# The second pass as one software pipeline over 64 mixing groups, with the steps of the next sequence laid between them

### Which function is being tuned?

```python
def _L1_attn_b_ref(x, w_qkv, w_o, log_p, log_a, w1, b1, w2, b2):    # H = 16 heads, D = 64, hidden 32
    qkv = jnp.dot(x, w_qkv).reshape(Bx, Lx, 3, H, D)
    ...
    q, k, v = (qkv[0], qkv[1], qkv[2])
    q = _apply_rope(q, cos, sin)
    k = _apply_rope(k, cos, sin)
    scores = jnp.einsum('bhid,bhjd->bhij', q, k) * scale
    dist = jnp.abs(pos[None, :] - pos[:, None])
    kerple = -p * jnp.log1p(a * dist[None])
    ...
    combined = jnp.concatenate([attn_t, kerple_t], axis=-1)         # 2 * H values for each (i, j)
    hdn = jax.nn.gelu(jnp.dot(combined, w1) + b1, approximate=False)
    refined = jnp.dot(hdn, w2) + b2
    ...
    scores = scores + kerple[None] + refined
    scores = jnp.where(causal[None, None], scores, -jnp.inf)
    weights = jax.nn.softmax(scores, axis=-1)
    out = jnp.einsum('bhij,bhjd->bhid', weights, v)
    return jnp.dot(out, w_o)

x = x + _L1_attn_b_ref(_layernorm(x, axis=-1), ...)
x = x + _L1_ffn_ref(_layernorm(x, axis=-1), ...)    # x @ W.T + b and a low-rank delta
```

### What was edited?

The layout of the first pass moves so that the second has room for the raw scores, the transposed weights and the mixed groups in tiles of their own; the first pass computes the same. In the second pass all 64 groups of a sequence form one loop. Between the gelu of group n and that of group n+1, each engine does a part of something else: the exponential of group n-4, transposes and copies, the scores of the next block, the weighted values of the block before, and in blocks 2 and 3 the normalisation and the q and k projections of the next sequence (its v projection and its block 0 scores come after the loop, and in a start section for the first sequence; after the last sequence the work for a next one is done on a spare copy). The projection weights come in pieces through a ring of four. The mixing keeps six banks, and all else takes turns in banks 0 and 1, through `use`. The transposed quarters of even key blocks are emptied by VectorE, those of odd ones by ScalarE. The diff is cut to its core.

```diff
@@ layout of the second pass
-        REGIONS = [v.rearrange("p a b -> p (a b)") for v in (S, FREG)]
+        QT, KT = t(8, T), t(8, T)
+        raw = t(E_HEADS, T)
+        probs_T = t(TT, P * E_HEADS).rearrange("p jb (i h) -> p jb i h", h=E_HEADS)
+        mixed_even, mixed_odd = t(3 * 4 * T), t(2 * 4 * T)
+        tr_in, tr_psum, xT_ready = both_sem("tr_in"), both_sem("tr_psum"), front_sem("xT_ready")
+        e_w = [mixing_sem(f"e_w{k}") for k in range(4)]
...
+        def emptied_by(ib, q, jb):
+            return "act" if jb % 2 else "dve"
+        def tp_count(ib, q):
+            return 4 * sum(range(1, ib + 1)) + (q + 1) * (ib + 1)
+        def raw_block(a):
+            return (a + 1) % TT
...
@@ TensorE
+            def use(uses, key, by):
+                uses.add(key, by)
+                if len(uses.uses) > 2:
+                    _, earlier_by, n = uses.table[uses.uses[-3]]
+                    pe.wait_ge(e_taken_act if earlier_by == "act" else e_taken_dve, n)
+                return uses.bank(key)
...
+            def transposed(ib, q, jbs):
+                for jb in jbs:
+                    if jb <= ib:
+                        to = use(body_uses, ("T", ib, q, jb), emptied_by(ib, q, jb))
+                        if jb == 0:
+                            pe.wait_ge(e_div, GROUPS * ib + 4 * q + 4)
+                            if q < 3:
+                                pe.wait_ge(e_zero, 3 * ib + q + 1)
+                        for g4 in range(4):
+                            ins = nc.tensor.transpose(to[:, P * g4:P * (g4 + 1)], mixed(ib, 4 * q + g4, P * jb, P * (jb + 1)), ident)
+                        ins.then_inc(e_tp, 1)
+            def attended(ib):
+                for by, sem_ in (("act", e_taken_act), ("dve", e_taken_dve)):
+                    emptied = [body_uses.emptied(("T", ib, 3, jb)) for jb in range(ib + 1) if emptied_by(ib, 3, jb) == by]
+                    if emptied:
+                        pe.wait_ge(sem_, max(emptied))
+                for j in range(2):
+                    to = use(body_uses, ("pv", ib, j), "act")
+                    for c in range(4 * j, 4 * j + 4):
+                        for a in range(2):
+                            o = to[64 * a:64 * a + E_HD, P * (c % 4):P * (c % 4 + 1)]
+                            for jb in range(ib + 1):
+                                ins = mm(o, V[:, jb, 2 * c + a, :], probs_T[:, jb, :, 2 * c + a], start=jb == 0, stop=jb == ib)
+                    ins.then_inc(e_pv, 1)
+            def output(ib):
+                to = use(body_uses, ("y", ib), "dve")
+                for c in range(8):
+                    if c % 4 == 0:
+                        pe.wait_ge(e_taken_act, body_uses.emptied(("pv", ib, c // 4)))
+                    ins = mm(to[:, 0:D], e_oT[:, P * c:P * (c + 1)], W["e_out"][:, D * c:D * (c + 1)], start=c == 0, stop=c == 7)
+                ins.then_inc(e_y, 1)
...
+            with pe.Fori(0, B) as b:
+                mix(0)
+                mix(1)
+                for ib in range(TT):
+                    for g in range(GROUPS):
+                        n = GROUPS * ib + g
+                        if n + 2 < TT * GROUPS:
+                            mix(n + 2)
+                        mix_back(n)
+                        if ib and g in (1, 2):
+                            transposed(ib - 1, 2, range(2 * g - 2, 2 * g))
+                        if ib == 2 and g == 2:
+                            features(body_uses, "x", 0)
+                        if ib and g in (3, 4):
+                            transposed(ib - 1, 3, range(2 * g - 6, 2 * g - 4))
+                        if ib and g == 5:
+                            attended(ib - 1)
+                        if ib and g == 7:
+                            output(ib - 1)
+                        if ib < 3 and 0 <= g - SCORES_FROM[ib] < 8:
+                            score(body_uses, ib, 2 * (g - SCORES_FROM[ib]))
+                            score(body_uses, ib, 2 * (g - SCORES_FROM[ib]) + 1)
+                        if g in (9, 10):
+                            transposed(ib, 0, range(2 * g - 18, 2 * g - 16))
+                        if ib == 2 and g >= 12:
+                            project(body_uses, g - 12)
+                        if ib == 3 and g < 12:
+                            project(body_uses, 4 + g)
+                        if g in (13, 14):
+                            transposed(ib, 1, range(2 * g - 26, 2 * g - 24))
+                for h in range(8):
+                    score(body_uses, 3, h)
+                transposed(3, 2, range(4))
+                for h in range(8, 16):
+                    score(body_uses, 3, h)
+                transposed(3, 3, range(4))
+                attended(3)
...
@@ SyncE
+            def sequence(b):
+                sp.wait_ge(e_copied, 1)
+                sp.dma_start(x_in, tokens(after_front[bass.ds(b + 1, 1)])).then_inc(x_loaded, 16)
+                for m in range(4):
+                    load_piece(m)
+                sp.wait_ge(e_taken_act, body_uses.emptied(("score", 0, 15)))
+                for q in range(4):
+                    into_mixing_layout(0, 1, q)
+                sp.wait_ge(e_taken_act, body_uses.emptied(("score", 1, 15)))
...
+                sp.dma_start(tokens(out[bass.ds(b, 1)]), X).then_inc(out_stored, 16)
+                end_of(4)
+            sp.sem_inc(out_stored, 1)
+            load_pair(0)
...
@@ ScalarE
-                for ib in range(TT):
-                    for g in range(GROUPS):
-                        n = GROUPS * ib + g
-                        act.wait_ge(e_hadd, n + 1)
-                        hid = e_hidden[:, n % 2, :, 0:width(ib, g)]
-                        A(hid, hid, ACT.Gelu).then_inc(e_gelu, 1)
-                    for g in range(GROUPS):
-                        if g % 4 == 0:
-                            act.wait_ge(e_nmx, 4 * ib + g // 4 + 1)
-                        f = mixed(ib, g, 0, width(ib, g))
-                        A(f, f, ACT.Exp, bias=negmx[:, g:g + 1], accum_out=e_sum[:, g:g + 1]).then_inc(e_exp, 1)
-                    for k in range(dve_copies(ib), 4 * (ib + 1)):
-                        gq, jb = k // (ib + 1), k % (ib + 1)
-                        act.wait_ge(e_tp, 4 * sum(range(1, ib + 1)) + k + 1)
-                        A(probs_T(ib)[:, jb, 32 * gq:32 * gq + 32, :].rearrange("p i h -> p (i h)"), PS[:, 2 + k % 4, :],
-                          ACT.Copy).then_inc(e_ptc_act, 1)
-                    if ib + 1 < TT:
...
+            def exponential(ib, g):
+                if g % 4 == 0:
+                    act.wait_ge(e_nmx, 4 * ib + g // 4 + 1)
+                f = mixed(ib, g, 0, width(ib, g))
+                A(f, f, ACT.Exp, bias=negmx[:, ib % 2, g:g + 1], accum_out=e_sum[:, ib % 2, g:g + 1]).then_inc(e_exp, 1)
+            def transposed_to_sbuf(ib, q, jbs):
+                for jb in jbs:
+                    if jb <= ib and emptied_by(ib, q, jb) == "act":
+                        act.wait_ge(e_tp, tp_count(ib, q) - ib + jb)
+                        if q == 0 and ib:
+                            act.wait_ge(e_pv, 2 * ib)
+                        A(probs_T[:, jb, 32 * q:32 * q + 32, :].rearrange("p i h -> p (i h)"), body_uses.bank(("T", ib, q, jb)),
+                          ACT.Copy).then_inc(e_taken_act, 1)
...
+            def gelu(n):
+                hid = e_hidden[:, n % 2, :, 0:width(n // GROUPS, n % GROUPS)]
+                act.wait_ge(e_hadd, n + 1)
+                A(hid, hid, ACT.Gelu).then_inc(e_gelu, 1)
...
+                for ib in range(TT):
+                    for g in range(GROUPS):
+                        gelu(GROUPS * ib + g)
+                        if g >= 4:
+                            exponential(ib, g - 4)
+                        if ib and g < 2:
+                            exponential(ib - 1, 12 + 2 * g)
+                            exponential(ib - 1, 13 + 2 * g)
+                        if ib and g in (1, 2):
+                            transposed_to_sbuf(ib - 1, 2, range(2 * g - 2, 2 * g))
+                        if ib == 2 and g == 2:
+                            features(body_uses, "x", 0, XT)
+                        if ib and g in (3, 4):
+                            transposed_to_sbuf(ib - 1, 3, range(2 * g - 6, 2 * g - 4))
+                        if ib and g == 5:
+                            attended_to_sbuf(ib - 1)
+                        if ib < 3 and 0 <= g - SCORES_FROM[ib] < 8:
+                            for h in (2 * (g - SCORES_FROM[ib]), 2 * (g - SCORES_FROM[ib]) + 1):
+                                raw_to_sbuf(body_uses, ib, h, ib)
+                        if g in (9, 10):
+                            transposed_to_sbuf(ib, 0, range(2 * g - 18, 2 * g - 16))
+                        if g in (13, 14):
+                            transposed_to_sbuf(ib, 1, range(2 * g - 26, 2 * g - 24))
+                for g in range(12, 16):
+                    exponential(3, g)
```

(203 more changed lines are left out.)

1551 lines of the change are left out of this document (773 added, 778 removed).

### What does the profiler show before the change?

One profiled execution on the slowest core, in us unless ns is written; L12 is line 12 of the kernel. 1 busy time (PEld: TensorE's weight loads), 2 busy tenths in 40 slices (PEclk: granted clock), 3 DMA queues, 4 the chain that ended last, 5 costly groups with the idle time before them and its releaser, 6 DMA issues.

```text
span 4587.9 us, 55676 instructions
## 1 busy us (share of the span) xinstructions
PE 3488.8 (76%) x19898; PEld 1810.3 (39%) x19898; DVE 2241.7 (49%) x6019; ACT 1674.8 (37%) x3845; POOL 1019.7 (22%) x1432
## 2 busy tenths in 40 slices
PE   5787677876787678778778778777688787787777
PEld 3444353434343344334243343334343342443433
DVE  4535745385617652673434534344443434345343
ACT  1243322342154224325424524335344254245243
POOL 0111411151024211252222122121121212221221
PEclk9797878887888779787987978978878878878788
DMA  2000000000000000001212111111212112021111
GB/s 79 5 1 1 5 5 1 1 0 10 1 1 0 6 0 1 0 30 29 51 33 42 34 34 40 36 47 34 53 22 50 37 31 49 32 42 34 34 40 36
DMA packets 88867, 113.25 MB, mean 25 GB/s; under 512 B 17121, under 2 KB 82657, under 8 KB 87138
## 3 DMA queue, kind: packets, MB, share of 16 engines
q1 hardware_dynamic: 88546, 109.18, 10.2%
HBM read 33.66 MB, written 4.19 MB: 8 GB/s over the span
## 4 chain that ended last, share of the span: by engine, by line
PE 44%; DVE 19%; SPq 11%; ACT 8%; issue 8%; DMA 5%; POOL 5%; DVEq 0%; POOLq 0%
SPq L381 11%; PE banks L1593 6%; DMA work<-work 4%; DVE work L982 4%; PE banks L1528 4%; PE banks L1366 4%; PE banks L1549 3%; ACT work L724 3%; PE banks L1507 3%; PE banks L1565 3%; PE banks L1508 3%; PE banks L1308 2%; DVE work L1155 2%; DVE work L1147 2%; PE banks L1379 2%
## 5 line engine op out<-in xcount | busy, mean ns | idle before, releaser
L509 POOL TENSOR_TENSOR work<-work,weights_e 128x224 f32<-128x224 f32 (+15 forms) x512 | 339.4, 665 | 1419.6 <-PE banks L1549 1419.5
L1549 PE MATMUL banks<-work,weights_e 32*64 32x32 f32 (+15 forms) x4096 | 416.7, 490 | 213.8 <-DMA work<-work 186.6
L719 ACT ACTIVATE work<-work 128x448 f32<-128x448 f32 (+15 forms) x512 | 334.5, 656 | 656.2 <-DVE work L1118 656.1
L1118 DVE TENSOR_TENSOR work<-banks,e_hidden_table 128x448 f32<-128x448 f32 (+15 forms) x512 | 366.8, 720 | 165.8 <-PE banks L1549 165.7
L1565 PE MATMUL banks<-work,weights_e 128*64 128x32 f32 (+15 forms) x2048 | 405.3, 482 | 45.6 <-ACT work L719 45.6
L1132 DVE CUSTOM_DVE_ANT_0 work<-banks,work 128x224 f32<-128x224 f32 (+15 forms) x512 | 225.9, 441 | 395.4 <-PE banks L1565 366.2
L1581 PE MATMUL banks<-weights_a,work 128*128 128x128 f32 x1280 | 283.5, 371 | 137.9 <-DVE work L1147 101.3
L1593 PE MATMUL banks<-work 128*64 128x128 f32 x2560 | 305.3, 402 | 6.6 <-ACT work L729 6.6
L1549 PEld LDWEIGHTS banks<-work,weights_e 32*64 32x64 f32 x4096 | 130.5, 156 | 455.5 <-DMA work<-work 231.8
L1160 DVE TENSOR_TENSOR work<-banks,work 128x128 f32<-128x128 f32 x32 | 9.3, 291 | 604.1 <-PE banks L1600 604.1
L1581 PEld LDWEIGHTS banks<-weights_a,work 128*128 128x128 f32 x1280 | 199.2, 180 | 231.5 <-issue 88.7
(11 more groups left out here) (267 smaller groups left out, 5986.4 us busy)
## 6 DMA issues: line engine op xcount, KB each, us to landing
work<-w_proj_dram SPq DMA_DIRECT2D x8, 2560.0 KB, 10.1
work<-work SPq DMA_DIRECT2D x32, 256.0 KB
work<-work SPq DMA_DIRECT2D x32, 240.0 KB
work<-work SPq DMA_DIRECT2D x32, 224.0 KB
work<-work SPq DMA_DIRECT2D x32, 208.0 KB
work<-work SPq DMA_DIRECT2D x32, 192.0 KB
work<-work SPq DMA_DIRECT2D x32, 176.0 KB
work<-work SPq DMA_DIRECT2D x32, 160.0 KB
```

The costliest lines, as they stand in the source:

```text
L509: G.tensor_tensor(f, f, e_bias_table[:, table_at(ib, g):table_at(ib, g) + w], ALU.add).then_inc(e_fk, 1)
L719: A(hid, hid, ACT.Gelu).then_inc(e_gelu, 1)
L1118: V_.tensor_tensor(e_hidden[:, n % 2, :, 0:w], PS[:, k:k + 2, 0:w], e_hidden_table[:, :, first:first + w], ALU.add).then_inc(e_hadd, 1)
L1549: ins = mm(PS[at:at + 64, 2 + 2 * (n % 2) + r // 2, 0:width(ib, g)], W["e_mix_scores"][rows_, 64 * r:64 * (r + 1)], f[rows_, :], start=Tru ...
```

### How long did it take before?

| | |
|---|---|
| time, median of 3 runs | 4584.12 us (4582.58 to 4592.23) |
| profiled execution, its own time | 4589.62 us |
| its span | 4587.9 us |
| PE, PEld busy | 3488.8 us (76%), 1810.3 us (39%) |
| DVE busy | 2241.7 us (49%) |
| ACT busy | 1674.8 us (37%) |
| POOL busy | 1019.7 us (22%) |
| mean granted TensorE clock | 0.830 |

### Did it help?

Run time went up by 15.3%.

The changed kernel takes 5287.1 us (4 runs, 5276.73 to 5297.04) against 4583.35 us before: ratio 1.153, 95% interval 1.1502 to 1.1559. It is 704 us slower. The forecast was 4715 us, 4540 to 4890: the right side and the right main cause, but only a fifth of the size.

What follows compares the result with a forecast made beforehand. The prediction took ScalarE, with its table loads, as the bound: 241 us of loop work, 30 of stalls and about 60 of tail make 331 per sequence. Eight, plus 2012 and 62, give 4722 us; it predicted 4715, range 4540 to 4890.

Steps and rivals of the forecast that it cites:

- The main cause: Second pass: alternating gelu and exponential adds 127 us of table loads per sequence to ScalarE, making it the bound.
- The count: Table loads on ScalarE: 24 switches in block 0 and 28 in each other, 108 per sequence in place of 9.
- ScalarE's work: Second pass: ScalarE's 130 us per sequence grow to 257, of which the loop of 64 groups holds at least 241.
- the stall term: Loop of 64 groups: 30 us per sequence added to ScalarE's 241 for waits on weighted values, transposes and score copies.
- the tail: After the last gelu: last exponentials, transposes, weighted values, layer norm, store and turnaround stay serial, about 60 us per sequence.
- my sum of 4722: Whole kernel: eight sequences of 331 us, the first pass of about 2012 us and a start section of 62 us.
- the waits: Loop: ScalarE's next gelu waits during weighted values (15.5 us for block 3's), and transposes and score copies share two banks.
- The start section: Between the first pass and the first sequence's loop: 62 us, counted once.
- The gain that the pipeline was to bring: Second pass: filling handoff holes, taken alone, could bring a sequence near TensorE's 252 us and the total near 4070.

Runs made afterwards that it cites:

- the exponentials in fours: Changed kernel with exponentials taken four at a time, after the gelus of groups 5, 9, 13 and group 0 of the next block: 4963.4 us, ratio 1.0812.

### Why was the prediction right in direction and too small?

**The main cause is as forecast: ScalarE changes its function table between gelu and exponential in nearly every group.** The count, 108 loads per sequence in place of 9, was exact, and ScalarE's work was nearly so, forecast at 257 us per sequence and measured at 263. Of the 704 us, 517 come back when the loads alone are taken out (5287.1 to 4770.3 us), and 88 loads per sequence added to the old kernel, each pair with an exponential of one column, nothing else changed, cost it 595 us (4592 to 5187 us). The Trainium skill has the rule in ScalarE: Activation LUTs, "Table sets: the hidden batching unit": calls are to be grouped by table set. These runs bear it out, with a load of 1283 ns and no drain seen.

**The step that failed is the stall term.** I took the loop of 64 groups as ScalarE's work, 241 us, plus 30 for stalls. ScalarE's work in the loop was 245 us, but the loop of the third sequence took 339: 94 us in which ScalarE stood idle in the loop that it was to bound. That is 64 us too few, which with 4 more for ScalarE and 4 fewer for the tail makes the measured 395 us per sequence where I had 331: eight times, 515 of the 553 us that my sum of 4722 fell short of the profiled span of 5275. I had named the waits (transposes, score copies, weighted values) and priced them far too low: ScalarE waited 31 us for transposes, 27 for scores, 23 for weighted values and 10 for VectorE before a gelu.

Two things make them long. The first is a ring across two in-order queues: gelu n+1 stands behind the copies of group n, the copies wait for TensorE's scores or transposes, these stand behind the mixing back, and that waits for gelu n. Moving the gelu ahead of the copies, loads kept, gave back 220 us (5287.1 to 5067.5), 27 of the 64 per sequence, and 147 us with the loads gone (4770.3 to 4623.0).

The second is that ScalarE isn't the bound of every block. In block 3 it is busy for 65 of 111 us, so 46 of the 94 idle us lie there. TensorE has the projections in its queue then and is busy for 83 us. Block 3 took 111 us with the loads, 107 without, and 104 to 109 with the gelu ahead or the exponentials in fours. Added up block by block, with ScalarE's 48, 62 and 71 us and those 107, the loop comes to 288 us before any further stall, where one bound over all four gave 241. What makes block 3 as long as it is wasn't tried.

**A load costs less than its length.** Taking out 107 loads of 1.283 us per sequence and nothing else returned 0.60 us for each (395.4 to 331.6 us). Block 3 gained only 4 us by it: its loads lay in waits.

**The start section was mis-sized.** I gave it 62 us, so that the loop would begin at 2012 + 62 = 2074 us; in the trace it begins at 2116. Projections through two banks, four matmuls each, come every 2.8 us, where in the kernel before four took 1.7 back to back, and the 16 transfers for the first block stand bare at its end, 16 us in which no other engine works. The part of the span outside the sequences grew by 86 us, from 2026 to 2112. The tail from the last gelu to the next sequence, forecast at 60 us, took 56.

**The gain that the pipeline was to bring is small.** With the loads gone and the gelu ahead, a sequence takes 313 us against 320 before: 57 us in eight, which the start section outweighs, and the whole is still 0.8% slower (4623.0 us). Even the 7 us per sequence aren't shown to be the pipeline's: that kernel makes one load per sequence and the one before nine, and eight loads last 10 us. TensorE is busy for 256 us of a sequence in the changed kernel without switches, and what is idle lies in handoffs: projections waited 120 us in all for VectorE to empty one of the two shared banks, with the gelu ahead as without, with loads as without. That this and the serial 56 us behind the loop hold the rest was read from the trace and not tried.

**The clock followed.** Over the second pass it was 0.83 before, 0.75 after and 0.84 without the switches. In the groups of block 1 it was 0.56 with loads, TensorE busy for 55 of 81 us and waiting for a gelu between its pieces, and 0.85 without. Levels are 1.2 and 2.4 GHz, so the first two blocks ran mostly at the lower one; block 0 stayed at 0.50 without the loads too. TensorE's busy time per sequence was 276 us after and 256 without the switches, 160 us in eight: an estimate of the most that the clock had in the 517 us. How much it had, rather than the wait itself, wasn't separated.

### What carries over to other kernels?

Before interleaving two stages, list each engine's functions in the new order: two ScalarE functions that loaded tables once per block load them once per group, and 1.28 us each time is more than the gelu or the exponential itself. Then follow one round through the in-order queues: what another engine waits for should be issued ahead of copies that themselves wait for that engine. Find the bound of each stage by itself, since an engine that bounds three blocks may stand idle in the fourth. And a pipeline over iterations pays its start section once more than it has iterations; with eight, the part outside the sequences grew by 86 us, 2% here.

### What did the hardware show that I had not expected?

ScalarE was idle for 60% of a sequence in the old kernel, yet absorbed little: with 88 more loads per sequence and a short exponential after each of 48 gelus, it worked 976 us more over the second pass, and 595 us of them showed in the time. In the changed kernel a load cost 0.5 to 0.8 us in the end. In the loop ScalarE began a load as soon as it had finished the instruction before, even where the gelu behind it still had to wait: at 3128.34 us it began one of 1.28 us, and that gelu started at 3130.68, when VectorE was done, so that a load is hidden where ScalarE is early. And the first block ran at a clock of 0.50 both with the loads and without them, though TensorE was busy for 30 of 55 us in one and 29 of 36 in the other.
